# A top-32 selection on VectorE: another test for the rare case, another exact branch

**Profile.** How to read it: one execution, slowest core, us unless ns; L and a number is a source line. 1 busy time by engine, 2 the same in 40 slices (tenths; PEclk the granted TensorE clock), 3 DMA queues, 4 the chain that set the end, 5 groups by cost and what they waited for, 6 DMA issues and landing times. The chain is left out here.

```text
span 1112.1 us, 20953 instructions
## 1 busy us (share of the span) xinstructions
PE 945.5 (85%) x7732; PEld 588.5 (53%) x7732; DVE 825.8 (74%) x1713; ACT 652.7 (59%) x1044; POOL 300.2 (27%) x332
## 2 busy tenths in 40 slices
PE   5996949999999999998698998538788888899697
PEld 5975814444444444444466885324455556735455
DVE  4776778999999999980446987888877776278347
ACT  3432405878887887877245435149999999401212
POOL 1000078889800000000120532004555553000001
PEclk9999957999999999999789997557688999898989
DMA  5868651222222322210402307202165225780000
GB/s 181 297 239 289 247 145 46 80 76 79 77 82 74 82 76 82 75 31 1 117 1 86 100 16 204 85 1 62 30 172 144 59 61 161 232 198 12 1 0 20
DMA packets 99321, 111.83 MB, mean 101 GB/s; under 512 B 26658, under 2 KB 75731, under 8 KB 99219
## 3 DMA queue, kind: packets, MB, share of 16 engines
q1 hardware_dynamic: 96802, 109.50, 32.9%
q10 hardware_dynamic: 2416, 0.99, 0.4%
HBM read 80.95 MB, written 29.43 MB: 99 GB/s over the span
## 5 line engine op out<-in xcount | busy, mean ns | idle before, releaser
L835 ACT ACTIVATE pT<-bank 128x512 f32<-128x512 f32 x512 | 278.4, 597 | 95.1 <-PE bank L752 74.1
L857 DVE TENSOR_REDUCE rmax<-bank 128x2 f32<-128x1024 f32 x256 | 307.3, 1223 | 28.1 <-PE bank L720 27.2
L764 PE MATMUL bank<-pT,V 128*17 128x256 f32 x2048 | 161.8, 388 | 4.7 <-ACT oT L841 4.5
L1736 PE MATMUL bank<-K1s,qs 97*128 97x512 f32 x256 | 119.7, 570 | 50.7 <-ACT below L1845 30.9
L752 PEld LDWEIGHTS bank<-qs,ks 49*128 49x128 f32 x1024 | 78.1, 187 | 113.1 <-ACT pT L835 99.6
L752 PE MATMUL bank<-qs,ks 49*128 49x256 f32 x1024 | 130.5, 333 | 2.3 <-ACT pT L835 0.5
L720 PE MATMUL bank<-ks,qs 49*128 49x512 f32 x512 | 111.0, 429 | 16.3 <-DMA ks<-k_parts_d 9.1
L2008 POOL TENSOR_TENSOR total<-total,work 128x1024 f32<-128x1024 f32 x40 | 94.9, 2380 | 34.6 <-ACT work L1854 33.7
L1736 PEld LDWEIGHTS bank<-K1s,qs 97*128 97x128 f32 x256 | 55.6, 229 | 66.8 <-ACT below L1845 32.0
L1906 DVE MAX8 cand<-work 128x8 f32<-128x128 f32 x384 | 76.6, 283 | 0.0
L764 PEld LDWEIGHTS bank<-pT,V 128*17 128x17 f32 x2048 | 34.5, 95 | 63.5 <-ACT pT L835 42.7
(11 more groups left out here) (468 smaller groups left out, 1804.3 us busy)
## 6 DMA issues: line engine op xcount, KB each, us to landing
k_parts_d<-kparts SPq DMA_DIRECT2D x48, 512.0 KB
ks<-k_parts_d SPq DMA_DIRECT2D x381, 64.0 KB, 2.2
K1s<-k_parts_d SPq DMA_DIRECT2D x96, 128.0 KB
cn<-in_ctx SPq DMA_DIRECT2D x32, 384.0 KB, 3.5
cx<-in_ctx SPq DMA_DIRECT2D x16, 384.0 KB, 5.3
w<-in_L_ffn_w SPq DMA_DIRECT2D x32, 128.0 KB, 2.3
w2e<-in_L_ffn_w SPq DMA_DIRECT2D x16, 128.0 KB, 2.5
W<-in_L_xattn_W SPq DMA_DIRECT2D x2, 1024.0 KB, 7.8
```

Source lines behind the costliest of these rows:

```text
L764: t = pe.matmul(bank[32 * c:32 * c + VW, 7, a * S:(a + 1) * S], V[:, b * NCH + 4 * g + c, h, :], pT[:, (at + 2 * (c // 2) + a) % 8, c % 2 ...
L835: p_made.up(act.activation(pT[:, at % 8, :], bank[:, 4 + at % 3, :], ACT.Exp))
L857: max_read.up(dve.tensor_reduce(rmax[p % 2][:, :, qt, c], bank[:, b0:b0 + 2, :], AX.X, ALU.max))
L1736: m = pe.matmul(bank[:, b0 + c, :], qs1[0:NROW1, b * H1 + h, q], K1s[h][0:NROW1, keys], start=True, stop=(what == "new"))
```

**Old kernel.**

- median of 3 runs: 1111.6 us (1110.15 to 1113.37)
- profiled execution, its own time: 1113.37 us
- its span in the profile: 1112.1 us
- PE, DVE, ACT, POOL busy over the span: 85%, 74%, 59%, 27%
- 700 to 750 us: PE, DVE, ACT, POOL busy: 19.55, 44.08, 14.39, 0.10 us
- 850 to 900 us: PE, DVE, ACT, POOL busy: 39.77, 37.92, 48.75, 26.21 us

**Computes.**

```python
Q = (x_text @ Wq).reshape(Bb, Tt, H, DH)          # 2, 256, 4, 32
K = (x_vision @ Wk).reshape(Bb, Gg, H, DH)        # 2, 4096, 4, 32
scores = jnp.einsum('bthd,bghd->bhtg', Q, K) / np.sqrt(DH).astype(np.float32)
scores = jnp.where(vision_mask[:, None, None, :], scores, -jnp.inf)
topv, topi = jax.lax.top_k(scores, K_TOP)         # K_TOP = 32 of 4096
probs = jax.nn.softmax(topv, axis=-1)
attn = jnp.zeros_like(scores).at[bi, hi, ti, topi].set(probs)
attn_mean = attn.mean(axis=1)
V = x_vision @ Wv
c_t = jnp.einsum('btg,bgd->btd', attn_mean, V)
```

**Modification.**

- The candidate rounds run all four pairs of MAX8 and MATCH_REPLACE8 (before: the last round had only the MAX8) and then take one more MAX8, `rest8`, whose first value is the 33rd. The row's flag is max(worst, 33rd) >= 32nd. The counting pass over the 256 candidates, with its accumulated count, is gone; the flag's sum is compared with 0, not with 128 x 32.
- The exact branch makes its first 8 values from the row itself (before: taken from the candidate rounds), and then rewrites the row, in place, to 0 where it holds LOW and to -1e18 elsewhere. Its threshold is 0.
- ScalarE's scale in `mark_below` is the constant -STEEP. The tile `steep`, GpSimd's memsets of it and GpSimd's wait ahead of each are gone; VectorE waits for the mark of tile t - 2 directly.

```diff
--- before.py
+++ after.py
@@ -1585,16 +1585,16 @@
     GC = 128
     NG = S2 // GC
     NQ = 8
-    NEX = 9
+    NEX = 10
     NCN = 4
-    LOW, FAR = -3e38, 1e30
+    LOW = -3e38
     STEEP = 2.0 ** 66
     below = sb("below", [P, S2], BF16)
     minus = sb("minus", [P, P], BF16)
     cand = sb("cand", [P, NG, 8])
     cleft = sb("cleft", [P, NG * 8])
     top = [sb(f"top{j}", [P, KTOP]) for j in range(2)]
-    count, steep = sb("count", [P, 1]), sb("steep", [P, 2])
+    rest8 = sb("rest8", [P, 8])
     worst, over = sb("worst", [P, 1]), sb("over", [P, 1])
     over_i = [sb(f"over_i{j}", [1, 1], I32) for j in range(2)]
     ntop, steep_thr = sb("ntop", [P, 2]), sb("steep_thr", [P, 2])
@@ -1615,8 +1615,8 @@
     cn_in = [flag(f"cn_in{j}") for j in range(NCN)]
     s_made, s_taken, sel, over_made, over_summed, over_in, exact, picked = (flag(n) for n in (
         "s_made", "s_taken", "sel", "over_made", "over_summed", "over_in", "exact", "picked"))
-    lsum_made, ebias_made, added, below_made, steep_usual, e_summed = (flag(n) for n in (
-        "lsum_made", "ebias_made", "added", "below_made", "steep_usual", "e_summed"))
+    lsum_made, ebias_made, added, below_made, e_summed = (flag(n) for n in (
+        "lsum_made", "ebias_made", "added", "below_made", "e_summed"))
     late_added = flag("late_added")
     total_turned, aT_made, c0_made, c0_copied, tm_in, tmask_made, c0_turned, c0T_made = (flag(n) for n in (
         "total_turned", "aT_made", "c0_made", "c0_copied", "tm_in", "tmask_made", "c0_turned", "c0T_made"))
@@ -1843,7 +1843,7 @@
                 act.wait_ge(*s_made.at(nth["cut", t - 1, k + n - 1] + 1))
             part = slice(k * 1024, (k + n) * 1024)
             below_made.up(act.activation(below[:, part], home(t)[:, part], ACT.Relu, bias=steep_thr[:, t % 2:t % 2 + 1],
-                                         scale=steep[:, t % 2:t % 2 + 1]), n)
+                                         scale=-STEEP), n)

         def exps(t, k):
             at = nth["cut", t, k]
@@ -1917,17 +1917,13 @@
             if t >= 2:
                 dve.wait_ge(*ebias_made.at(t - 1))
             take8(top[j][:, 0:8], cand[:, :, :].rearrange("p g k -> p (g k)"), cleft[:, :], sel)
-            for k in range(1, KTOP // 8 - 1):
+            for k in range(1, KTOP // 8):
                 take8(top[j][:, 8 * k:8 * k + 8], cleft[:, :], cleft[:, :], sel)
+            dve.tensor_reduce(worst[:, :], cand[:, :, 7], AX.X, ALU.max)
             dve.wait_ge(*sel.at(sel.n))
-            sel.up(dve.max(top[j][:, KTOP - 8:KTOP], cleft[:, :]))
-            dve.tensor_reduce(worst[:, :], cand[:, :, 7], AX.X, ALU.max)
-
+            sel.up(dve.max(rest8[:, :], cleft[:, :]))
             dve.wait_ge(*sel.at(sel.n))
-            sel.up(dve.tensor_scalar(cleft[:, :], cand[:, :, :].rearrange("p g k -> p (g k)"), top[j][:, KTOP - 1:KTOP], None,
-                                     ALU.is_ge, ALU.add, accum_out=count[:, :]))
-            dve.wait_ge(*sel.at(sel.n))
-            over_made.up(dve.tensor_scalar(over[:, :], worst[:, :], top[j][:, KTOP - 1:KTOP], count[:, :], ALU.is_ge, ALU.add))
+            over_made.up(dve.tensor_scalar(over[:, :], worst[:, :], rest8[:, 0:1], top[j][:, KTOP - 1:KTOP], ALU.max, ALU.is_ge))

         def over_to_sbuf(t):
             dve.wait_ge(*over_summed.at(t + 1))
@@ -1938,15 +1934,16 @@
         def settle(t):
             j = t % 2
             dve.wait_ge(*over_in.at(t + 1))
-            dve.wait_ge(*steep_usual.at(max(t + 1, 2)))
+            if t >= 2:
+                dve.wait_ge(*below_made.at(4 * (t - 1)))
             dve.reg_load(flagged, over_i[j][0:1, 0:1])
-            with dve.If_ne(flagged, P * KTOP):
-                exact.up(dve.match_replace(home(t)[:, :], top[j][:, 0:8], home(t)[:, :], LOW))
-                for k in range(1, KTOP // 8):
+            with dve.If_ne(flagged, 0):
+                for k in range(KTOP // 8):
                     take8(top[j][:, 8 * k:8 * k + 8], home(t)[:, :], home(t)[:, :], exact)
-                exact.up(dve.memset(steep[:, j:j + 1], 1.0))
-                exact.up(dve.memset(steep_thr[:, j:j + 1], FAR))
-            with dve.If_eq(flagged, P * KTOP):
+                dve.wait_ge(*exact.at(NEX * t + 8))
+                exact.up(dve.tensor_scalar(home(t)[:, :], home(t)[:, :], LOW, -1e18, ALU.not_equal, ALU.mult))
+                exact.up(dve.memset(steep_thr[:, j:j + 1], 0.0))
+            with dve.If_eq(flagged, 0):
                 dve.tensor_scalar(steep_thr[:, j:j + 1], top[j][:, KTOP - 1:KTOP], STEEP, None, ALU.mult).then_inc(exact.sem, NEX)
             dve.wait_ge(*exact.at(NEX * (t + 1)))
             picked.up(dve.tensor_scalar(ntop[:, j:j + 1], top[j][:, 0:1], -1.0, None, ALU.mult))
@@ -1991,12 +1988,7 @@
         copy_c0(NGRP - 1)

     def best_pool():
-        for j in range(2):
-            steep_usual.up(pool.memset(steep[:, j:j + 1], -STEEP))
         for t in range(LATE):
-
-            pool.wait_ge(*below_made.at(4 * (t + 1)))
-            steep_usual.up(pool.memset(steep[:, t % 2:t % 2 + 1], -STEEP))
             if t % H1 == 0:
                 continue
             acc = total[t // H1 % 3]
```

**Predicted.** VectorE alone was taken to set the pace in the first tile's exact branch, with ScalarE and TensorE waiting. 4.43 + 0.1 + 2.34 = 6.9 us on 1111.6 gave 1118.5 us, range 1115.8 to 1121.3.

**Effect.** Slower: a run takes 0.52% more time than it did.

The changed kernel takes 1117.09 us (median of 16 runs, 1112.26 to 1121.08), the kernel before 1111.58 us (median of 16). The ratio is 1.0052 with a 95% interval of 1.0035 to 1.0069, which is 5.8 us (3.9 to 7.7) on 1111.6 us.

A forecast was written before the change was run, and what follows sets the result against it.

The forecast's parts named there:

- That the same tile is flagged: Top-32 stage: old and new test flag the same tiles, so the first of 16 still enters the exact branch.
- The stated way to the other side: First tile's flag: old count alone raised it, new test does not; about 32 us go, about 1080 us; faster 0.06.
- That the branch lies on the path with its whole length: Exact branch, first tile: ScalarE and TensorE wait for VectorE, so all 6.9 us added there shift everything later.
- The sum: Exact branch on VectorE: 4.43 for the first maximum, 0.1 load, 2.34 compare-and-multiply, 6.9 us more in all.
- 0.1 for a load of match values: Exact branch: loading match values for the first maximum, now computed from the row, adds about 0.1 us.
- the rival size of 4.4 us: Exact branch: the wide multiply runs at 4.4 us like other whole-row operations, giving 1120.6 us; no separate chance given.
- That the longer rounds cost nothing: Candidate rounds, other fifteen tiles: 0.35 us more, 0.5 with hand-overs, fits VectorE's 1.84 us wait for the flag's sum.
- That the constant scale brings nothing: ScalarE's mark in the top-32 stage: nothing expected from the constant scale.

**Why the prediction was right.**

The cause of the slower time is the exact branch, which one of 16 tiles enters and which grew by one whole-row MAX8 and one whole-row rewrite. In the profiles it is 39.16 us long where it was 32.74 us, and the engines behind it stand still for longer by as much: ScalarE 38.48 us against 32.02 us, TensorE 34.44 us against 28.12 us. Those 6.4 us are inside the measured 5.8 us (3.9 to 7.7). With the MAX8 alone taken out of the branch again the kernel was at 1.0008 of the kernel before (0.9985 to 1.0030). With the whole branch taken out (the first tile then keeps the choice among its candidates) the kernel before and the changed one were level, at 0.9691 and 0.9698, with some 4.8 us of uncertainty between them. So the MAX8's part is shown in the time; the rewrite's 2.3 us are read from the trace, where they lie on the same chain, and no run has them by themselves.

- **That the same tile is flagged.** The prediction argued from the test itself: the eighth candidate of a group, or a tie of the 33rd value with the 32nd, raises the old flag and the new one. In the trace after, the first tile and no other has operations over 4,096 columns. The stated way to the other side, a flag that is no longer raised and a time of about 1080 us, did not come about; its price was close, as the changed kernel with no tile in the branch took 1078.92 us.

- **That the branch lies on the path with its whole length.** It was read from one line: ScalarE stood still for 32.02 us until VectorE's `ntop`. The kernel before without the branch was 34.3 us faster (31.0 to 37.6), against 31.7 us of branch beyond a usual tile. No part of it shows as hidden or given back later in the stage, and by the interval that is at most 0.7 us.

- **The sum.** It was 4.43 us for the MAX8, 0.1 for a load of match values and 2.34 for the rewrite, 6.9 in all, and the branch grew by 6.42 us. The MAX8 took 4.47 us. The 0.1 for a load of match values was wrong: the branch before had four of them and the longer one has four too (92 ns each), because the replacement of the first 8 values had its load before the change too. The rewrite took 2.29 us; its 2.34 came from a line through two narrower operations (154 ns at 1 column, 427 ns at 512), and the rival size of 4.4 us, that of the whole-row MAX8, was wrong. By the Trainium skill, page "VectorE: DVE Perf Modes", section "The perf-mode tier table", `tensor_scalar` on fp32 in SBUF runs at twice the basic rate, with 1,227 ns for 2,048 elements; 2.29 us for 4,096 agrees. What else the sum missed lies at the head of the branch: from the end of the cast to the first operation over the row passed 1.04 us before and 0.73 us after. With these 0.3 us, the load and the 0.05 us of the rewrite the difference of 0.5 us is accounted for, but for terms of under 0.1 us that go both ways.

- **That the longer rounds cost nothing.** They add 0.35 to 0.5 us to VectorE in each tile. The argument was VectorE's wait for the flag's sum, 1.84 us per tile. A dose of two more MAX8s per tile, 13.8 us of work in all, left the time where it was (ratio 1.0052 both times, to within about 3.7 us), while that wait shrank from 18.1 to 3.1 us. With the old rounds put back into the changed kernel it did not get faster (1.0080, 1.0049 to 1.0111).

- **That the constant scale brings nothing.** The prediction gave no reason, and the runs do not settle it. The constant does shorten ScalarE's mark, from 2.13 us to 2.04 us for 2,048 columns, 2.9 us over the stage. As ScalarE is busy for 48.5 of 50 us in the middle of the stage, one would look for most of those 2.9 us in the time. With the scale read from a tile again the kernel was at 1.0062 (1.0037 to 1.0086), where the changed one has 1.0052 (1.0035 to 1.0069), and the stretch from the first mark to the last exponential was 212.84 us against 213.01 us. Neither shows a gain from the constant. But the intervals would hide up to about 4 us, and that stretch took 211.1 to 214.2 us in the traces of the experiments. A gain of 1 to 3 us stays possible; that the forecast came out without it is no proof of this step.

The predicted 1118.5 us stands 1.4 us above the measured median, in part because the branch grew by 0.5 us less than the sum. The rest is less than what the runs leave open, as the interval of the difference reaches 1.9 us to each side.

**What to carry to other kernels.**

A rare branch that only one of 16 tiles enters can decide the time, if it is serial and all engines wait for it: price it by the stop of the engine behind it (32 us here, one line of the profile), ahead of anything that happens in every tile. Work added to an engine vanishes in the wait that ends its step, up to the length of that wait; here the waits summed to 18.1 us and swallowed 13.8 us of added MAX8s. A shorter instruction on the engine that looks fullest (2.9 us of ScalarE's work here) is no gain until the time shows one, and one trace of each kernel can't show it where the same stretch differs by 3 us or more from trace to trace.

**What the runs showed of the hardware that was not expected.**

- Between the cast of the flag's sum and the first whole-row operation of the taken branch VectorE stood still for 0.72 to 0.85 us in the four traces where that operation is a MAX8, and for 1.05 and 1.45 us in the two where it is a MATCH_REPLACE8 with its MATCH_VALUE_LOAD. No run here tells why.
- An ACTIVATE over 128 x 2,048 with its scale from a tile took 2.13 us, with a constant scale 2.04 us (medians of 30).
- TensorE's granted clock was 0.50 of full speed, its lower level of 1.2 GHz, when the first mark released it after its stop of some 30 us, and full only 11 to 16 us after that mark in the six traces with a stop: 15.7 us in the kernel before (mark at 736.18 us, a mean of 0.70 from 746 to 756 us) and 11.4 us in the changed one (mark at 747.15 us, a mean of 0.92 from 757 to 767 us). It had been 0.50 ahead of the stop as well, where TensorE was busy for 9.98 of 10 us, for the most part with small matmuls (264 from 700 to 710 us in the kernel before). In the two traces without any stop it was full 9 and 12 us after the first mark: in the kernel before without its branch, 0.50 from 700 to 710 us, 0.67 from 710 to 720 us and 1.00 from 720 to 730 us. The clock thus rose at about the same point of the work with the stop and without it, and leaving the branch out gave back 34.3 us (31.0 to 37.6) for 31.7 us of branch.
